# DLRM interaction kernel: a group's Gram product as four 32 by 32 matmuls, one per sample and column strip

**Profiler page.** How to read it: one execution, slowest core, us unless ns; L and a number is a source line. 1 busy time by engine, 2 the same in 40 slices (tenths; PEclk the granted TensorE clock), 3 DMA queues, 4 the chain that set the end, 5 groups by cost and what they waited for, 6 DMA issues and landing times.

```text
span 183.9 us, 3303 instructions
## 1 busy us (share of the span) xinstructions
PE 138.8 (75%) x1104; PEld 131.8 (72%) x1104; DVE 81.4 (44%) x332; ACT 76.3 (42%) x323; POOL 121.7 (66%) x133
## 2 busy tenths in 40 slices
PE   0040469875989999585979999666889997965995
PEld 0030369874989799584979799556889897954994
DVE  2000027864541278453540369744621298698001
ACT  0021107764540267443450257633521287588101
POOL 2777777777777777777777777778778778750000
PEclk9999999999999999798799999997899999999699
DMA  1269943333333333333333333333333333330000
GB/s 15 86 180 338 351 135 95 108 118 94 105 115 103 100 114 102 98 114 102 98 114 105 94 114 108 94 114 106 98 110 112 93 112 112 94 107 7 0 0 0
DMA packets 8059, 19.62 MB, mean 107 GB/s; under 512 B 2657, under 2 KB 2785, under 8 KB 8050
## 3 DMA queue, kind: packets, MB, share of 16 engines
q0 software_dynamic: 6144, 16.79, 30.8%
q1 hardware_dynamic: 1474, 2.72, 4.5%
q10 hardware_dynamic: 432, 0.00, 0.1%
HBM read 19.50 MB, written 0.00 MB: 106 GB/s over the span
## 4 chain that ended last, share of the span: by engine, by line
POOL 51%; PE 20%; issue 19%; DVE 4%; DMA 4%; POOLq 1%; ACT 0%
POOL emb L167 51%; PE gram_ps L337 6%; PE mlp_ps L347 5%; PE gram_ps L347 4%; DVE dots L134 3%; DMA emb<-in_tables,rows 3%; PE embT_ps L321 3%; PE mlp_ps L357 2%; DMA ids_sb<-in_ids 1%; POOLq L49 1%; DVE rows L242 0%; PE mlp_ps L362 0%; DVE h2T L272 0%; DVE embT L250 0%; ACT y_sb L211 0%
## 5 line engine op out<-in xcount | busy, mean ns | idle before, releaser
L167 POOL DMA_INDIRECT emb<-in_tables,rows x128 | 121.2, 947 | 41.1 <-issue 38.4
L337 PE MATMUL gram_ps<-embT 128*128 128x128 f32 x512 | 67.1, 289 | 3.9 <-DVE embT L250 3.5
L337 PEld LDWEIGHTS gram_ps<-embT 128*128 128x128 f32 x512 | 64.5, 205 | 5.1 <-DVE embT L250 3.9
L134 ACT ACTIVATE dots<-gram_ps 32x32 f32<-32x32 f32 (+3 forms) x272 | 50.2, 185 | 37.1 <-PE gram_ps L337 34.3
L321 PE MATMUL embT_ps<-ident,emb 128*128 128x128 f32 x256 | 37.9, 295 | 34.0 <-DMA emb<-in_tables,rows 34.0
L134 DVE COPY dots<-gram_ps 32x32 f32<-32x32 f32 (+3 forms) x272 | 51.2, 188 | 19.7 <-PE gram_ps L337 16.0
L321 PEld LDWEIGHTS embT_ps<-ident,emb 128*128 128x128 f32 x256 | 31.0, 151 | 37.1 <-DMA emb<-in_tables,rows 26.3
L250 DVE COPY embT<-embT_ps 128x512 f32<-128x512 f32 (+1 forms) x34 | 22.3, 659 | 33.8 <-DMA dense<-in_dense_t 20.7
L190 ACT ACTIVATE embT<-embT_ps 128x512 f32<-128x512 f32 (+1 forms) x34 | 19.5, 572 | 25.3 <-PE embT_ps L321 24.6
L347 PE MATMUL mlp_ps<-dots,w 128*128 128x128 f32 x128 | 16.9, 296 | 4.8 <-DVE dots L134 4.8
L347 PEld LDWEIGHTS mlp_ps<-dots,w 128*128 128x128 f32 x128 | 16.2, 209 | 5.6 <-issue 3.2
(11 more groups left out here) (12 smaller groups left out, 10.0 us busy)
## 6 DMA issues: line engine op xcount, KB each, us to landing
emb<-in_tables,rows POOLq DMA_INDIRECT x128, 2.8
w<-in_w SPq DMA_DIRECT2D x8, 256.0 KB, 5.1
w<-in_w SPq DMA_DIRECT2D x1, 512.0 KB, 8.7
ids_sb<-in_ids SPq DMA_DIRECT2D x1, 65.0 KB, 1.9
dense<-in_dense_t SPq DMA_DIRECT2D x1, 32.0 KB, 8.3
w<-in_w ACTq DMA_DIRECT2D x1, 1.0 KB, 2.1
b<-in_b ACTq DMA_DIRECT2D x1, 2.0 KB, 1.8
b<-in_b ACTq DMA_DIRECT2D x1, 1.0 KB, 1.8
```

The lines of the kernel that those rows point to most:

```text
L134: return copy(dst, src.rearrange("i g j -> i j g"), *args)
L167: pool.indirect_dma_start(emb[:, slot, :], None, tables, bass.IndirectOffsetOnAxis(rows[h][:, g:g + 1], 0),).then_inc(signal(k, slot), 16)
L337: last = pe.matmul(gram_ps[n % 2][:, g, :], e, e, start=(c == 0), stop=(c == CHUNKS - 1))
```

**Old kernel.**

| What | Value |
|---|---|
| Median time | 185.7 us (three runs: 184.18, 185.70, 185.72) |
| Profiled execution, span of the core | 183.9 us |
| Profiled execution, own time | one of the runs, not listed apart |
| PE (TensorE matmul) busy | 138.8 us, 75%, 1104 instructions |
| PEld (TensorE weight load) busy | 131.8 us, 72%, 1104 instructions |
| GpSimd (POOL) busy | 121.7 us, 66% |
| VectorE (DVE) / ScalarE (ACT) busy | 81.4 us / 76.3 us |
| Mean granted TensorE clock | 0.963 of full speed |
| Chain that ended last, by engine | POOL 51%, PE 20%, issue 19%, DVE 4%, DMA 4% |

**Reference program.**

```python
e = jnp.stack([tbl_0[ids[:, 0]], tbl_1[ids[:, 1]], ..., tbl_31[ids[:, 31]]], axis=1)   # [512, 32, 256]
iu, ju = jnp.triu_indices(32, k=1)
z = jnp.einsum('bnd,bmd->bnm', e, e)[:, iu, ju]
h = jnp.concatenate([z, dense_ctx], axis=1)                 # [512, 512]
h = jnp.maximum(h @ W_top1 + b_top1, 0.0)                   # [512, 512]
h = jnp.maximum(h @ W_top2 + b_top2, 0.0)                   # [512, 256]
y = h @ W_top3                                              # [512, 1]
```

**Patch.** In the Gram product, the one matmul of 128 weight columns by 128 moving columns becomes four of 32 by 32. Each takes the 32 columns of one sample as weights and as moving data, over the same 128 rows, and writes the sample's diagonal block at the PSUM partitions of that sample. The off-diagonal blocks, which nothing reads, are no longer written. Nothing else is changed but a constant and blank lines.

```diff
 JO = FIELDS // SPG
+TILE = 32
 QUAD_SAMPLES = QUAD * SPG
...
                 for g in range(unit(k, n)[1]):
                     for c in range(CHUNKS):
-                        e = embT[:, n % 2, c, g, :]
-                        last = pe.matmul(gram_ps[n % 2][:, g, :], e, e,
-                                         start=(c == 0), stop=(c == CHUNKS - 1))
+                        for t in range(0, P, TILE):
+                            e = embT[:, n % 2, c, g, t:t + TILE]
+                            last = pe.matmul(gram_ps[n % 2][t:t + TILE, g, t:t + TILE], e, e,
+                                             start=(c == 0), stop=(c == CHUNKS - 1))
                 last.then_inc(gram_done, 1)
```

**Effect.** Slower: a run takes 1.2% more time than it did.

The median went from 185.68 us to 187.63 us (five runs each; 184.18 to 185.72 before, 186.63 to 188.02 after). The ratio is 1.0117, with a 95% interval of 1.0074 to 1.0159: the change makes the kernel slower by about 1.2%. The profiled execution after took 188.02 us, the longest of the five, with a span of 186.2 us against 183.9 us.

The account below looks back on a forecast made before the run. The prediction took POOL's gathers to bound the kernel until the last row lands; some tenths off the last Gram product, with layers 1 to 3 unchanged, summed to 0 to -0.5 us, giving 185.6 us, range 183.5 to 208 us.

Parts of the forecast that it names:

- the gathers set the pace: Until the last embedding row lands, POOL's gathers bound the kernel: 0.94 us plus 0.30 us issue each, about 160 us for 128.
- the price of a strip: In the Gram product, a record with a quarter of the moving columns costs about 28 ns, four of them 112, as before.
- if strips overlap, less: In the Gram product, overlapping strips would cost less than the 112 ns taken for four records; no size given.
- The rival: Gram loads and matmuls don't overlap, or each has a fixed cost: 56 ns per record, TensorE behind, time about 212 us.
- 6.2 of slack: In the steady state TensorE is busy 33.78 us of 40, leaving about 6.2 us for extra Gram cost per batch.
- the last unit's Gram product: The only Gram work on the path after the gathers: 0.91 us, which may lose some tenths.
- with layers 1 to 3 unchanged: The layers behind the Gram product keep their old cost, so the sum is 0 to -0.5 us.
- The forecast of no change: Whole kernel: records stay cheap, sum 0 to -0.5 us, 185.6 us predicted; chance of within 1% 0.52.
- slower by over 1%: Whole kernel: the outcome of a time more than 1% above before, given a chance of 0.38.

**Why the prediction was right and wrong.**

**Right: the gathers set the pace.** The prediction held that the steady state is bound by the gathers, about 1.25 us each, and that only what follows the last one counts. POOL's busy time per 40 us is 30.25 us before and after, and with the strips kept in the first three of the four batches alone the kernel took 185.63 us against 185.66.

**Right in direction, far off in size: the price of a strip.** The prediction took 28 ns per record, a quarter of the 114 ns of a whole one, so no saving, "if strips overlap, less". They overlap: a unit's 64 records took 0.75 to 1.0 us at the upper clock, where 16 whole ones took 1.95 us; at 0.75 that is 12 ns a record, under half of the 28. The Trainium skill, "TensorE: Matmul & The Clock Gate", "Part 3: Packing small matmuls — row/col tiling", says that tiles on separate parts of the array compute concurrently; the trace agrees, with 64 records in 0.75 us. The rival, in which small records cost 56 ns and TensorE falls behind to 212 us, didn't come about at all. Its sum was off as well: 14 us less 6.2 of slack is about 8 us a batch, not 7, so some 217 us. The 0.91 us that the prediction called the last unit's Gram product is, by the order of the program, that of the unit before it, of the same size; the last one's runs while VectorE copies.

**Wrong, and this decided the outcome: "with layers 1 to 3 unchanged".** The forecast of no change summed 0 to -0.5 us by taking everything behind the Gram product at its old price. Layer 1 changed its price. That the measured time still lies in the range of 183.5 to 208 us, and in the case "slower by over 1%" with its chance of 0.38, is luck: that room was there for costly small records, which didn't occur. The main cause of the slower kernel is the granted clock: the Gram product was also what kept TensorE busy while it waited for gathers. Without that load (busy 1.78 us of 150 to 155 us, in place of 4.69) the clock fell to 1.2 GHz in the last batch, and was still there when the last sample's products were ready; the first half of layer 1 then took 6.74 us in place of 5.44, and 3.8 at the upper level. The number that shows it: matmuls with unread results, added behind the strips, kept the clock up (0.97 or more of full speed over each run) and brought the time from 187.63 us to 184.59, with the first half of layer 1 in 3.84 us. The converse fits: half of the Gram work left out, with whole matmuls and no strips, took 186.36 us against 185.66, a small loss (0.1 to 1.0%) from less work. The Trainium skill, "TensorE: Matmul & The Clock Gate", "HAM oscillation — how this bites in real kernels", describes bursts of matmuls that are short beside the transfers they wait for, and a clock that falls between them; the trace agrees on the pattern, with shorter waits than the 3 to 5 us of the page's example: 1.8 to 1.9 us of transposes and strips per unit, waits of 2.83 and 2.20 us for gathers, then a clock of 0.50.

**Not foreseen: a later start of layer 1, by 0.97 us.** In the profiled execution the 2.3 us split into 1.30 us in layer 1 and 0.97 us ahead of it. Two things go with the second part. One is the low clock again: the four transposes on the chain took 1.11 us in place of 0.66. The other is the longer program: packets of TensorE's instructions are fetched by DMA among the last gathers, and the gathers issued just ahead of them landed in 3.6 to 4.6 us in place of 2.7 to 2.8. That the packet delays the gather is inferred from this coincidence (31 of 31 late gathers in eight traces); no run moved a packet alone. The Trainium skill, "Runtime: NRT & Kernel Launch", section "Instruction fetch mechanics", says that the sequencer fetches the next page by its own DMA queue while it runs the current one, mostly hidden; the trace agrees on the fetch, in packets of 16 KB, and where gathers are on the path the late landings speak against its being hidden. How much of the 0.97 us each is worth stays open. Two kernels with strips in the last batch had the late landing but these transposes at the upper clock (0.67 us): with strips in the last batch alone layer 1 began at 171.09 us, and with the unread matmuls added behind the strips at 171.23, against 170.33 with whole matmuls in the last batch. So a late landing without the low clock there goes with 0.8 to 0.9 us. But the low clock without a late landing does as much: with half of the Gram work left out layer 1 began at 171.06 us. Two further kernels with whole matmuls, one with 64 small and one with 6 large unread records added to each unit of the last batch, were made to part the two and didn't, because TensorE itself fell behind the gathers in both.

**What to carry to other kernels.**

A stage that hides behind transfers may still be what keeps TensorE's clock up for the stage after it. Before making such a stage cheaper, look at which work follows the last transfer, and price that work at both clock levels; here the first half of layer 1 took 3.8 us at the upper one and 6.7 us when most of it ran at the lower, against a saving of 0.3 us on the path. If the stage is worth shortening, put the freed time to use, or test with throwaway matmuls whether the clock is what was lost.

**What the runs showed of the hardware.**

- Four matmuls on separate 32-column strips cost far less than their moving columns suggest: 64 records of 128x32 in 0.75 us at best, 12 ns a record, against 114 ns for one of 128x128, a quarter of which is 28.
- The kernel before paid for the clock too: its first half of layer 1 took 5.44 us where 3.8 is the price at the upper level. These 1.6 us are not much less than the whole change cost (1.95 us).
- A low clock cost nothing where the work hid behind gathers: with strips in the first three batches alone it was 0.74 from 60 to 100 us, and the time was that of before.
- One instruction packet of about 16 KB took 1.0 to 1.5 us of a DMA engine among the last gathers, and a gather issued just ahead of it landed 0.9 to 1.8 us later than the others.
